# A graph network with a gated expert layer: one of four score differences on ScalarE, spread column sums, tile numbers kept in registers

**Profiler page.** The page is one execution under the profiler, slowest core; times in us unless marked ns, Lnnn a source line. Parts: engine busy times, 40 slices in busy tenths (PEclk is TensorE's granted clock), DMA queues, the critical chain, the costliest instruction groups (busy, mean ns, idle before and its releaser), DMA issues. The chain is left out here.

```text
span 2320.1 us, 37489 instructions
## 1 busy us (share of the span) xinstructions
PE 1572.1 (68%) x9434; PEld 1301.0 (56%) x9435; DVE 1852.3 (80%) x4340; ACT 779.0 (34%) x2118; POOL 1108.9 (48%) x1118
## 2 busy tenths in 40 slices
PE   0699375777767777456665676635988888897760
PEld 0355254666666666255565565523877777786650
DVE  8999838889888998667787877766599999967548
ACT  0699342333333333311111111112544444432220
POOL 0000004777777775067777777710377777700000
PEclk9999677788878878778877878756799999996555
DMA  4000012333333334133333333351011112227013
GB/s 88 1 0 0 0 34 75 104 102 103 103 102 104 102 104 78 44 100 105 107 103 105 103 104 105 103 107 55 17 34 35 35 34 43 34 37 197 1 38 107
DMA packets 67390, 165.53 MB, mean 71 GB/s; under 512 B 21249, under 2 KB 30451, under 8 KB 66974
## 3 DMA queue, kind: packets, MB, share of 16 engines
q0 software_dynamic: 48896, 111.99, 19.0%
q1 hardware_dynamic: 17558, 48.46, 7.4%
q10 hardware_dynamic: 770, 3.20, 0.4%
HBM read 137.72 MB, written 25.85 MB: 70 GB/s over the span
## 5 line engine op out<-in xcount | busy, mean ns | idle before, releaser
L403 POOL DMA_INDIRECT region_k<-kv_tab,idx x832 | 812.3, 976 | 706.0 <-SPq L284 453.1
L700 PE MATMUL PS<-region_v,region_x 128*125 128x136 f32 x1664 | 322.8, 351 | 127.2 <-DVE region_v L1152 125.9
L417 POOL DMA_INDIRECT region_c<-gate_tab,idx x280 | 295.8, 1056 | 220.3 <-DMA gate_tab<-hn 135.3
L700 PEld LDWEIGHTS PS<-region_v,region_x 128*125 128x125 f32 x1664 | 276.2, 242 | 168.2 <-DVE region_x L1113 139.9
L1113 DVE TENSOR_TENSOR region_x<-PS,region_x 125x136 f32 x832 | 249.4, 300 | 117.8 <-DVE region_x L1113 98.7
L725 PE MATMUL PS<-region_c,region_v 125*128 x1680 | 306.1, 340 | 0.5 <-ACT region_v L517 0.5
L725 PEld LDWEIGHTS PS<-region_c,region_v 125*128 125x128 f32 x1680 | 272.8, 246 | 0.8 <-issue 0.8
L526 ACT ACTIVATE region_v<-att 128x32 f32<-128x32 f32 x208 | 47.7, 229 | 643.5 <-DVE att L1143 643.5
L692 PE MATMUL PS<-ident,region_x 128*125 128x128 bf16 x848 | 113.1, 269 | 208.1 <-DVE region_x L1097 207.7
L768 PE MATMUL PS<-region_a,region_v 128*125 128x256 f32 x800 | 203.0, 399 | 60.6 <-ACT region_v L543 38.4
L692 PEld LDWEIGHTS PS<-ident,region_x 128*125 128x125 bf16 x848 | 83.8, 167 | 251.5 <-DVE region_x L1097 250.4
(11 more groups left out here) (226 smaller groups left out, 2391.2 us busy)
## 6 DMA issues: line engine op xcount, KB each, us to landing
region_k<-kv_tab,idx POOLq DMA_INDIRECT x832
expert_tab<-region_k SPq DMA_DIRECT2D x25, 448.0 KB
region_a<-expert_tab SPq DMA_DIRECT2D x13, 448.0 KB
kv_tab<-region_b SPq DMA_DIRECT2D x10, 560.0 KB
region_c<-gate_tab,idx POOLq DMA_INDIRECT x280, 2.5
region_x<-in_x SPq DMA_DIRECT2D x1, 2800.0 KB
x_tab<-region_x SPq DMA_DIRECT2D x5, 560.0 KB
region_x<-x_tab SPq DMA_DIRECT2D x1, 2800.0 KB
```

Source lines behind the costliest of these rows:

```text
L403: nc.gpsimd.indirect_dma_start(out=kv[:, g % RB1, j, :], out_offset=None, in_=kv_tab, in_offset=bass.IndirectOffsetOnAxis(ap=idx[0][:, g * ...
L417: nc.gpsimd.indirect_dma_start(out=GAT[:, c, :], out_offset=None, in_=gate_tab, in_offset=bass.IndirectOffsetOnAxis(ap=idx[1][:, c:c + 1], ...
L700: last = nc.tensor.matmul(bank(4 + j // 2)[0:NP, j % 2 * DV:(j % 2 + 1) * DV], S[:, rb, j, :], vals[:, par, j, :], start=True, stop=True)
```

**Timings so far.**

| what | value |
|---|---|
| time, median of 3 runs | 2324.26 us (2323.73 to 2326.31) |
| the profiled execution | 2321.94 us, span 2320.1 us |
| VectorE busy | 1852.3 us (80%) |
| TensorE busy | 1572.1 us (68%) |
| GpSimd busy | 1108.9 us (48%) |
| ScalarE busy | 779.0 us (34%) |
| 1700 to 1900 us (experts): VectorE, TensorE, GpSimd, ScalarE busy | 190.22, 167.55, 155.51, 88.52 us |
| 2040 to 2060 us: VectorE, GpSimd busy | 18.95, 0.00 us |
| 2060 to 2080 us: TensorE, VectorE busy | 20.00, 6.96 us |
| 2100 to 2190 us (gate chunks): TensorE busy, granted clock | 63.25 us, 0.55 |
| one chunk's transposes (16 matmuls, line 801) at 2144.04 us | 1.87 us |
| one chunk's add (line 822) to the next | 2141.93 to 2150.36 us |

**Reference program.**

```python
def gt_layer(rows, cols, embeds, qT, kT, vT, ln_s, ln_b):        # run twice, 8 heads of 16
    q, k, v = embeds[rows] @ qT, embeds[cols] @ kT, embeds[cols] @ vT
    att = exp(clip(einsum('ehd,ehd->eh', heads(q), heads(k)), -10, 10))
    res = att / segment_sum(att, rows)[rows] * heads(v)
    return layernorm(segment_sum(res, rows) + embeds) * ln_s + ln_b

# the experts' gate: attention over 32768 edges of the second list and the self loops
h = (x @ W_gat).reshape(M, 4, 4)
a_src, a_dst = (h * att_src).sum(-1), (h * att_dst).sum(-1)
e = leaky_relu(a_src[src] + a_dst[dst], 0.2)
ee = exp(e - segment_max(e, dst)[dst])
agg = segment_sum(h[src] * (ee / segment_sum(ee, dst)[dst]), dst)
scores = layernorm(agg + b_gat).mean_over_heads()
# then the best 2 of 4 experts per node: out += gate * (gelu(x @ W1[e] + b1[e]) @ W2[e] + b2[e])
```

**Modification.** In the attention loop the four column sums of the group before stand one at a time between the larger operations, and their tile numbers are read at the top of the group; TensorE waits for two of the sums before each pair of matmuls instead of for all four. In the expert stage the fourth difference of each group is made by ScalarE in four activations (one per head) into a buffer of its own; for this the gathered source score is stored negated, and the later operations have their signs turned. The estimates of the pace are new numbers. Half of the clearing of the running minimum goes to GpSimd, ahead of its gathers. The read-back of the experts' results also waits for the last minimum. In the gate's chunks the transposes run three chunks ahead instead of two, and a chunk's tile numbers are read once, kept in registers from its look-up to its add.

```diff
         CREDIT = 2
         slot_free = lambda c, k: c * CH + (k + 1 if k >= 2 else 2 - k)
 
-        FETCHED, MADE, FIRST = 5.02, 4.05, 14.0
+        FETCHED, MADE, FIRST = 5.4, 4.1, 16.0
         due = lambda g: FIRST + FETCHED * (g + 1)
 
         def groups_before(m, lag, first):
...
                     sp.dma_start(home(t)[lo:hi, :, :].rearrange("p e n -> p (e n)"), expert_tab[t, lo:hi, :]).then_inc(s_back[t % CH], 16)
 
             sp.wait_ge(MS["out"], UNITS)
+            sp.wait_ge(GS["own"], T2)
             for t in range(BACK):
                 fetch_back(t)
                 if t == CH - 1:
...
                         ).then_inc(s_kv[l][g % RB1], 16)
                 meet(pool, 2 + 2 * l)
             meet(pool, 5)
+            pool.wait_ge(s_x_tab, NCH * LANDED)
+            nc.gpsimd.memset(best[:, NT // 2:, :, :], BIG).then_inc(GS["half"], 1)
             pool.wait_ge(GS["tab"], LANDED)
             pool.sem_inc(s_held_pool, 1)
             for g in range(NG2):
...
                     last = nc.scalar.activation(mask[:, g % RING, j, :], iota_n[:, :], ACT.Square, bias=far[:, g * G + j:g * G + j + 1], scale=FAR)
                 last.then_inc(GS["mask"], 1)
 
+            def differences(g):
+
+                c = g * G + G - 1
+                act.wait_ge(GS["mask"], g + 1)
+                act.wait_ge(s_rows[g % RING], (g // RING + 1) * 16 * G)
+                if g >= 2:
+                    act.wait_ge(GS["own"], (g - 1) * G)
+                for h in range(HG):
+                    last = nc.scalar.activation(apart_a[:, g % 2, h, :], mask[:, g % RING, G - 1, :], ACT.Identity, bias=GAT[:, c, NF + h:NF + h + 1])
+                last.then_inc(GS["differ"], 1)
+
             act.wait_ge(GS["far"], 1)
             for m in range(UNITS):
                 for g in groups_before(m, 1, FETCHED * 2):
                     masks(g)
                 gelu(m)
-            for g in groups_before(UNITS, 1, FETCHED * 2):
-                masks(g)
+                for g in groups_before(m, 2, 0):
+                    differences(g)
+            for g in groups_before(UNITS, 2, 0):
+                if g in groups_before(UNITS, 1, FETCHED * 2):
+                    masks(g)
+                differences(g)
 
             def keep_transposed2(c):
                 for q in range(width(c) // 8):
...
             def add_up(e, par, g, rb):
 
                 pe.wait_ge(e["vals"], g + 1)
-                pe.wait_ge(e["sum"], (g + 1) * G)
                 for j in range(G):
+                    if j % 2 == 0:
+                        pe.wait_ge(e["sum"], g * G + j + 2)
                     last = nc.tensor.matmul(bank(4 + j // 2)[0:NP, j % 2 * DV:(j % 2 + 1) * DV], S[:, rb, j, :], vals[:, par, j, :], start=True, stop=True)
                     if j % 2:
                         last.then_inc(e["agg"], 1)
...
             transposed_S2(0)
             transposed_S2(1)
             pe.wait_ge(GS["adm"], 1)
-            for c in range(2):
-                look_up(c, tiles_of(c))
+            at = {0: tiles_of(0)}
+            look_up(0, at[0])
+            transposed_S2(2)
+            at[1] = tiles_of(1)
+            look_up(1, at[1])
             for c in range(NC):
+                if c + 3 < NC:
+                    transposed_S2(c + 3)
                 if c + 2 < NC:
-                    transposed_S2(c + 2)
-                    look_up(c + 2, tiles_of(c + 2))
-                add_messages(c, tiles_of(c))
+                    at[c + 2] = tiles_of(c + 2)
+                    look_up(c + 2, at[c + 2])
+                add_messages(c, at.pop(c))
 
         @block.vector
         def _(dve):
...
                 own.did(v.memset(AGG[:, :, :], 0.0))
                 own.wait()
 
-                def add_sums(g):
-                    _, at = nc.values_load_multi_w_load_instructions(
+                def tiles_at(g):
+                    return nc.values_load_multi_w_load_instructions(
                         tmap[0][0:1, ds(g * G, G)], engines=[v.engine], min_val=0, max_val=NT - 1,
-                        skip_runtime_bounds_check_because="it counts up to 24 comparisons")
-                    for j in range(G):
-                        sums = flat(AGG[:, ds(at[j], 1), :])
+                        skip_runtime_bounds_check_because="it counts up to 24 comparisons")[1]
+
+                def add_sum(g, at, j):
+                    sums = flat(AGG[:, ds(at[j], 1), :])
+                    if j % 2 == 0:
                         dve.wait_ge(e["agg"], g * GP + j // 2 + 1 + 2 * GP)
-                        dve.wait_ge(e["sum"], g * G + j + G)
-                        v.tensor_tensor(sums, bank(4 + j // 2)[0:NP, j % 2 * DV:(j % 2 + 1) * DV], sums, ALU.add).then_inc(e["sum"], 1)
+                    dve.wait_ge(e["sum"], g * G + j + G)
+                    v.tensor_tensor(sums, bank(4 + j // 2)[0:NP, j % 2 * DV:(j % 2 + 1) * DV], sums, ALU.add).then_inc(e["sum"], 1)
                 build_S(0, 0)
                 build_S(1, 1)
                 PER = 2
...
 
                             dve.wait_ge(D_[1]["dealt"], step + (1 if r == 0 else 0))
 
+                        if r > 0:
+                            at = tiles_at(g - 1)
                         dve.wait_ge(e["q"], g + 1)
                         dve.wait_ge(s_kv[l][rb], (it * (R1 // RB1) + r // RB1 + 1) * 16 * G)
                         o.did(v.tensor_tensor(prod[:, :, :], bank(2 + par).rearrange("p (j d) -> p j d", j=G), kv[:, rb, :, 0:D], ALU.mult))
...
                         o.wait()
                         o.did(v.tensor_reduce(logit[:, :, :], prod[:, :, :].rearrange("p j (h d) -> p j h d", h=H), AX.X, ALU.add))
                         some_tiles()
+                        if r > 0:
+                            add_sum(g - 1, at, 0)
                         o.wait()
                         v.tensor_scalar(att[:, par, :, :], logit[:, :, :], 10.0, -10.0, ALU.min, ALU.max).then_inc(e["clip"], 1)
+                        if r > 0:
+                            add_sum(g - 1, at, 1)
 
                         dve.wait_ge(e["agg"], g * GP + GP)
                         build_S((r + 2) % RB1, g + 2)
                         some_tiles()
                         if r > 0:
-                            add_sums(g - 1)
+                            add_sum(g - 1, at, 2)
 
                         dve.wait_ge(e["exp"], g + 1)
                         v.tensor_tensor(vals[:, par, :, 0:D].rearrange("p j (h d) -> p j h d", h=H),
                                         kv[:, rb, :, D:2 * D].rearrange("p j (h d) -> p j h d", h=H),
                                         vals[:, par, :, D:DV][:, :, :, None].broadcast_to([128, G, H, HD]), ALU.mult).then_inc(e["vals"], 1)
+                        if r > 0:
+                            add_sum(g - 1, at, 3)
 
                         if beside and third == 0:
                             hot_lanes(1, at_lane2[0:P2, half, :, :], lane_of2[0:P2, :, :], step)
                         if beside and third == 2:
                             hot_others(1, hot_other2[0:P2, half, :, :], at_lane2[0:P2, half, :, :], step)
                         assert o.n == PER
-                    add_sums(it * R1 + R1 - 1)
+                    at = tiles_at(it * R1 + R1 - 1)
+                    for j in range(G):
+                        add_sum(it * R1 + R1 - 1, at, j)
                 if l == 0:
                     keep_slots(1, (6, 7))
                     own.wait()
...
             dve.sem_inc(MS["evac"], RING)
 
             h_ = hn[:, :, 0:NF]
-            a_src, a_dst, top = hn[:, :, NF:DG], adm[:, :, 0, :], adm[:, :, 1, :]
+            less_src, a_dst, top = hn[:, :, NF:DG], adm[:, :, 0, :], adm[:, :, 1, :]
             over = lambda a, n=NF: a[:, None, :].broadcast_to([NP, NT, n])
             by_head = lambda a: a.rearrange("p t (h e) -> p t h e", h=HG)
             dve.wait_ge(NS[2]["hc"], NT + CREDIT)
...
             own.did(v.tensor_tensor(t16b[:, :, :], h_, over(gvec[:, 1, :]), ALU.mult))
             own.wait()
             own.did(v.tensor_reduce(a_dst, by_head(t16b[:, :, :]), AX.X, ALU.add))
-            v.tensor_reduce(a_src, by_head(t16[:, :, :]), AX.X, ALU.add).then_inc(GS["diff"], 1)
+            own.did(v.tensor_reduce(t4[:, :, :], by_head(t16[:, :, :]), AX.X, ALU.add))
+            own.wait()
+            v.tensor_scalar(less_src, t4[:, :, :], -1.0, None, ALU.mult).then_inc(GS["diff"], 1)
             v.tensor_scalar(far[:, :], loc[1][:, 0:T2], -FAR, None, ALU.mult).then_inc(GS["far"], 1)
             own.did(v.tensor_copy(loc16[:, :], loc[1][:, 0:T2]))
 
             dve.wait_ge(s_x_tab, NCH * LANDED)
-            own.did(v.memset(best[:, :, :, :], BIG))
-            own.wait()
+            own.did(v.memset(best[:, 0:NT // 2, :, :], BIG))
+            own.wait()
+            dve.wait_ge(GS["half"], 1)
 
             def keep_expert(m):
 
...
                 dve.wait_ge(s_rows[g % RING], (g // RING + 1) * 16 * G)
```

(29 more changed lines are left out.)

**Forecast.** The prediction took GpSimd's gathers to bound the edge layers, a nearly full VectorE the expert stage, and a buffer-reuse loop the gate chunks. It summed 2324 - 8 - 15 + 5 = 2306 us and predicted 2305 us, between 2287 and 2318.

**Outcome.** Run time went down by 1.2%.

The changed kernel takes 2296.9 us (2295.64 to 2298.67) against 2325.24 us before (the median with one run more), a ratio of 0.9879 with a 95% interval of 0.9862 to 0.9896. The time lies in the range, but two of the three stretches moved by more than the whole 28.3 us, one of them the wrong way, and the third by nearly as much. The stage lengths come from the first and last instructions of each stage in the two timelines.

A forecast was written before the change was run, and what follows sets the result against it.

The forecast's parts named there:

- the three stretches: The parts of the kernel the prediction treated separately: edge layers, expert stage and gate chunks, each bounded differently.
- -8 us for the attention loops: Edge layers: spreading the column sums was expected to save 8 us, as VectorE paces only the first layer slightly.
- -15 for the experts: Expert stage: 15 us expected, with 47 us of differences moved off VectorE but gate gathers needing 381 us.
- +5 for the gate's chunks: Gate chunks: a period of 8.75 us against 8.43 was to cost about 5 us over 17 chunks.
- that GpSimd sets the pace: Edge layers: GpSimd's 832 gathers take 1.28 us each, against 1.25 us when nothing holds them.
- the gathers stay: Edge layers: spreading the sums removes most of VectorE's 117.8 us idle, but the gathers remain, limiting the gain to 25 us.
- the 25 us that the loops could give: Edge layers: the most both layers together could gain, 0.03 us on each of 832 gathers.
- right mechanism: Expert stage: VectorE is nearly full, and moving 70 of 280 differences to ScalarE takes 47 us off it.
- delay the gate gathers: Expert stage: gate gathers may start a few us later behind GpSimd's half of the clearing.
- The fear that ScalarE's waits would starve TensorE: Expert stage: differences waiting ahead of gelus leave no gain; with chunks losing 10 us, 2332 us; slower given 0.06.
- one term of it: Gate chunks: 1.1 us for register loads, counted in the loop of matrix, transposes, look-up and add.
- the 8.75 forecast: Gate chunks: period in us, summed from matrix, transposes, loads, look-up, add and hand-overs, against 8.43 before.

**Why the prediction was right, and where it was wrong.**

The forecast was 2305 us, faster; the kernel took 2296.9 us, 28.3 us less than before. Direction and range held, but the sum came out by luck, because its errors cancelled: -8 us for the attention loops, -15 for the experts and +5 for the gate's chunks were forecast; by the timelines it was +42.3, -44.5 and -23.1 us, and two of the three signs were wrong.

The main cause of the gain is the expert stage and the gate's chunks, 67.6 us together, of which the spread column sums take 42.3 us away again. With the sums together as before and the rest of the change kept, the kernel took 2256.79 us.

**Attention loops: that GpSimd sets the pace was right, the step "the gathers stay" failed.** GpSimd gathers keys and values there, and its gathers do set the pace: the idle time of VectorE's column sums, the adding of each group's products, fell from 117.8 to 20.2 us and bought nothing. But the time of a gather was taken as fixed, between 1.25 and 1.28 us with the gap, and it depends on what VectorE does at that moment. In the building of the one-hot matrix S, a VectorE operation of 0.67 us with two inputs in SBUF, a gather takes 1.37 us if it begins 0.1 us in, 1.10 if 0.4 us in, 0.95 if 0.6 us in, as if it waited for the operation to end. The spread sums brought two such operations, the building of S and the weighing of the values, from 2.3 to 2.5 us apart to 0.8 to 1.0 us, and the gathers over 1.1 us rose from 74 to 181 of 832. Gather time rose by 42.2 us, the loops by 42.3. That it is the second SBUF input, and not the dense work, was shown by taking one input of the building from PSUM in the second layer alone: gathers that began 0.1 to 0.3 us into it took 0.95 us again and the layer fell from 550.3 to 530.3 us, with the other layer at 554.6 instead of 557.1 us.

The 0.03 us between the mean of 1.28 and the undisturbed 1.25 us were misread as well. The forecast took them for waits on VectorE, in the first layer, and drew from them the 25 us that the loops could give and the 8 us that it expected. But no gather waited: in both layers of the kernel before each began about 0.30 us after the end of the one ahead of it. The excess was already long gathers, with a mean duration of 0.976 us instead of 0.95, and closing VectorE's gaps could not remove them.

Why so many gathers now begin just there is argued, not shown: before, the two operations lay 2.3 to 2.5 us apart, nearly two gathers' periods of 1.25 us, so a stream of gathers that missed one missed both; now they lie at different places in that period.

The Trainium skill says, on the page "SBUF — State Buffer", section "Who interferes with whom", that a VectorE instruction with two SBUF inputs contends with a GpSimd instruction that reads SBUF, because its second input comes through the shared read interface; in the section "Summary: rules for kernel authors" it says that the second one to issue is blocked until the first finishes. The trace agrees where the gather comes second: after the change, those that began 0.07 to 0.52 us into the building of S or the weighing ended 1.48 to 1.50 us after the start of that operation, wherever in it they began. Where VectorE comes second it shows no such wait: 106 buildings of S began while a gather ran and took 0.67 us like the 104 others. In which part of its time a gather reads SBUF, no run shows.

**Experts: right mechanism, wrong size.** Moving a quarter of the differences to ScalarE lets VectorE keep up with the gate gathers, as forecast: the last minimum was lowered 385 us after the first gather instead of 409. What the sum left out were the expert units behind it. Before, TensorE worked on for 24 us after the last lowering; with the new estimates of the pace only about 4 us are left. With the old three numbers and all else as changed, the stage was 21.9 us longer (411.2 instead of 389.3) and the kernel took 2317.03 us. With the new numbers but all differences on VectorE it was 25.6 us longer (414.9, on another chip, where the kernel's times put it at about 16 us). Both were needed: by the traces, against the 433.8 us before, the moved differences alone give 22.6 us and the three numbers alone 18.9, nearly the 44.5 us together. Nor did GpSimd's half of the clearing delay the gate gathers, as the forecast allowed for: the first began 135.3 us after the last gather of the layers, before and after. The fear that ScalarE's waits would starve TensorE did not come true: a window of 100 us that starts with the gate gathers has TensorE busy for 96.73 us, against 92.12 before. The first line is the changed kernel, the second the one before (columns as in the windows above: us, busy time of PE, PEld, DVE, ACT, POOL, then clock, DMA share, GB/s).

```profile
1699.00:1799.00 100.00, 96.73 (x647) 89.85 (x646) 88.12 (x144) 74.54 (x264) 76.90 (x76) 0.98 0.20 39
...
1655.00:1755.00 100.00, 92.12 (x608) 84.49 (x607) 95.70 (x148) 49.52 (x176) 77.57 (x74) 0.98 0.18 34
```

**Chunks: the loop was right, one term of it was not.** The selection matrix does wait for the add of the chunk that used its buffer, and the loop does run matrix, transposes, look-up, add. But the 1.1 us for register loads, counted between transposes and look-up, cost nothing there: the look-up begins as the transposes end, and the period is 7.09 us instead of the 8.75 forecast. Most of the rest, 0.5 us, is hand-overs, counted as 0.3 us: the four operations last 7.28 us together, 0.19 more than the period, as their ends overlap. The same loads between look-up and add do cost 1.09 us: with them put back there the period was 8.1 to 8.4 us and the kernel took 2313.82 us. Even then the chunks took 127.0 us instead of 132.0, so the transposes' new place was itself a small gain and not the loss forecast. The two places differ in the matmuls ahead of the loads: transposes with fixed addresses in one, a look-up with addresses from registers in the other. That this is the reason was not tested by itself.

**What to carry to other kernels.**

When GpSimd's indirect gathers set the pace, look at their durations one by one beside VectorE's operations: closing VectorE's idle gaps is worth nothing there, and moving operations with two SBUF inputs can make the gathers longer. Read one of the inputs from PSUM if a bank is free. In stages where estimates fix the order of two streams of work, see which stream trails at the end, since the trail is paid in full. Read registers once; here the loads also cost nothing behind work whose addresses are fixed.

**What was not expected of the hardware.**

A gather of 0.95 us that begins inside a VectorE operation with two SBUF inputs ends at a fixed time after that operation, and takes 0.42 us longer if it begins 0.1 us in; taking one input from PSUM leaves the operation at 0.67 us and the gather at 0.95 us. VectorE's operation takes no longer when it begins inside a gather. One list of tile numbers for TensorE's addresses cost a gap of 1.09 us behind matmuls addressed by registers and no gap behind transposes with fixed addresses.
